# A two-layer graph network with residual layer norm: halves of the features in turn, three residual products set later, z and residual kept by partition

**Profile.** The page is one execution under the profiler, slowest core; times in us unless marked ns, Lnnn a source line. Parts: engine busy times, 40 slices in busy tenths (PEclk is TensorE's granted clock), DMA queues, the critical chain, the costliest instruction groups (busy, mean ns, idle before and its releaser), DMA issues. The chain is left out here.

```text
span 571.3 us, 6690 instructions
## 1 busy us (share of the span) xinstructions
PE 517.7 (91%) x2606; PEld 287.9 (50%) x2606; DVE 238.2 (42%) x541; ACT 170.2 (30%) x319; POOL 43.4 (8%) x40
## 2 busy tenths in 40 slices
PE   2867879999999899999998999999979999999995
PEld 2534445444444454454444544544646566666663
DVE  4672377453655455464444424100132155233232
ACT  1444653243233234322432343211131122111111
POOL 5510103000300020030000100010000000000000
PEclk9997799999999999999999999999989999999998
DMA  6761044005430300130021001200427933212111
GB/s 149 132 154 37 16 175 204 2 18 179 144 147 27 82 8 0 39 79 0 10 64 36 0 1 48 61 10 10 112 60 163 419 79 90 59 45 55 45 46 36
DMA packets 28170, 43.44 MB, mean 76 GB/s; under 512 B 3240, under 2 KB 26645, under 8 KB 27367
## 3 DMA queue, kind: packets, MB, share of 16 engines
q1 hardware_dynamic: 26183, 41.53, 24.9%
q0 software_dynamic: 896, 0.90, 0.7%
q10 hardware_dynamic: 1056, 0.53, 0.3%
HBM read 24.85 MB, written 18.10 MB: 75 GB/s over the span
## 5 line engine op out<-in xcount | busy, mean ns | idle before, releaser
L1137 PE MATMUL bank<-counts 128*128 128x500 f32 (+2 forms) x426 | 192.1, 584 | 8.2 <-DVE counts L762 4.8
L740 DVE TENSOR_TENSOR work<-work 128x1024 f16<-128x1024 f16 (+4 forms) x164 | 110.5, 721 | 111.2 <-PE bank L1137 111.2
L1137 PE MATMUL bank<-counts,parts 125*128 125x500 f16 (+1 forms) x700 | 144.9, 351 | 5.5 <-ACT counts L1031 3.6
L1137 PE MATMUL bank<-parts,counts 125*125 125x512 f16 x625 | 137.8, 384 | 2.7 <-DVE parts L747 2.7
L1031 ACT CAST counts<-bank 128x500 f16<-128x500 f32 (+1 forms) x157 | 90.0, 577 | 118.6 <-PE bank L1137 118.5
L1137 PEld LDWEIGHTS bank<-parts,counts 125*125 125x125 f16 x625 | 86.0, 138 | 54.1 <-issue 3.2
L1137 PEld LDWEIGHTS bank<-counts 128*128 128x128 f32 (+1 forms) x426 | 73.2, 192 | 67.7 <-issue 56.8
L1137 PEld LDWEIGHTS bank<-counts,parts 125*128 125x128 f16 x700 | 61.2, 97 | 58.8 <-ACT counts L1031 4.3
L1137 PEld LDWEIGHTS bank<-work 128*128 128x128 f16 x625 | 48.9, 100 | 58.6 <-issue 44.7
L1137 PE MATMUL bank<-work 128*128 128x125 f16 x625 | 62.4, 223 | 2.5 <-issue 2.4
L962 DVE SCALAR_TENSOR_TENSOR work<-bank,udegree,work 125x256 f32<-125x256 f32 x25 | 12.1, 483 | 76.7 <-PE bank L1137 57.1
(11 more groups left out here) (104 smaller groups left out, 213.6 us busy)
## 6 DMA issues: line engine op xcount, KB each, us to landing
counts_strips<-counts SPq DMA_DIRECT2D x2, 3125.0 KB, 13.6
counts<-counts_strips SPq DMA_DIRECT2D x1, 6250.0 KB, 22.2
z_rows<-counts SPq DMA_DIRECT2D x25, 120.0 KB
work<-z_rows SPq DMA_DIRECT2D x5, 600.0 KB
work<-residual_rows SPq DMA_DIRECT2D x25, 120.0 KB
out_dram<-work SPq DMA_DIRECT2D x25, 120.0 KB
xs<-in_x SPq DMA_DIRECT2D x6, 480.0 KB
residual_rows<-xs SPq DMA_DIRECT2D x6, 480.0 KB
```

The source lines that it names most:

```text
L740: return V.tensor_tensor(hot[:, at % 2, 0:pairs, :, 0:r], each, mine, ALU.is_equal)
L1137: return M.matmul(o, a, b, start=start, stop=stop)
```

**Timings so far.**

- time: 575.7 us (574.27 to 577.16, three runs)
- profiled execution: 573.21 us, span 571.3 us
- TensorE busy: 517.7 us (91%)
- VectorE, ScalarE, GpSimd busy: 238.2, 170.2, 43.4 us
- mean granted TensorE clock: 0.979
- two reloads of z on the chain that ended last: 5.86 and 6.84 us
- DMA: 43.44 MB in 28,170 packets, 26,645 of them under 2 KB

**Task.**

```python
def sage_conv(x, edge_index, Wl, bl, Wr):          # 53,125 edges, 3,125 nodes
    src, dst = edge_index[0], edge_index[1]
    agg = segment_sum(x[src], dst, num_segments=N_NODES)
    cnt = segment_sum(ones, dst, num_segments=N_NODES)
    agg = agg / jnp.maximum(cnt, 1.0)[:, None]
    return agg @ Wl.T + bl + x @ Wr.T

h = relu(sage_conv(x, edge_index, W1l, b1l, W1r))   # 256 -> 512
out = sage_conv(h, edge_index, W2l, b2l, W2r)       # 512 -> 256
return layernorm(x + out)                           # over the 256 features, eps 1e-5
```

**Modification.**

- In steps 1 to 6 the sums of feature half 0 are made for all 25 tiles before those of half 1, and VectorE scales half 0 while half 1 is summed. Step 0 keeps its order.
- The last three tiles to be projected give z alone (256 columns). Their residual products are three blocks between the steps of the z scale; VectorE adds them after the split of the first chunk of z, and their stores stand ahead of the reload of chunk 3.
- z and the residual lie in DRAM as [125, 25, 256], so a partition's rows are contiguous.
- VectorE joins the next rows before the one-hot batches that stood ahead of them.
- The degrees of strip 1 are summed in step 0 and not at the end of the head; step 0 turns the rows of strip 2 two tiles later.
- The budget over which windows are spread is 2 us smaller in steps 0 to 4.

```diff
-    z_dram = nc.dram_tensor("z_rows", [N, D], fp32, kind="Internal").ap()
-    r_dram = nc.dram_tensor("residual_rows", [N, D], fp32, kind="Internal").ap()
+    z_dram = nc.dram_tensor("z_rows", [T, ST, D], fp32, kind="Internal").ap()
+    r_dram = nc.dram_tensor("residual_rows", [T, ST, D], fp32, kind="Internal").ap()
...
+        LATER = [(NFULL - 1, TPS - 2), (NFULL - 1, TPS - 1), (NFULL, 0)]
+        LATER_BANK = (6, 7, 5)
+        NOW = ST - len(LATER)
...
-            return plan + [("W", k) for k in range(made, WPS)] + [("G", 1)]
+            return plan + [("W", k) for k in range(made, WPS)]
...
                 pieces.append(("A", t, 0.86 * weight))
+                if s and t == 17:
+                    pieces.append(("F", 0, 0.0))
...
                 if build and s + 2 < NG:
-                    if t == 6:
+                    if s == 0 and t == 5:
+                        pieces.append(("G", 1, 0.3))
+                    if t == (6 if s else 8):
                         pieces.append(("R", s + 2, 0.3))
...
-            pieces.append(("F", 0, 0.0))
+            pieces += [("F", k, 0.0) for k in (range(FT) if s == 0 else (1,))]
...
             lead = 2.0
+            if s < NFULL - 1:
+                total -= 2.0
...
-                    sprayed(z_out[:, n % 2, :], z_dram[s * SB + n * T:s * SB + (n + 1) * T, :], z_stored[n % 2], True)
-                sp.wait_ge(r_added, s * TPS + tiles)
-                sprayed(xs_of(s)[:, 0:tiles, :], node_rows(r_dram, s * SB, tiles), r_stored, True)
+                    sprayed(z_out[:, n % 2, :], z_dram[:, s * TPS + n, :], z_stored[n % 2], True)
+                if s < NFULL - 1:
+                    sp.wait_ge(r_added, s * TPS + tiles)
+                    sprayed(xs, r_dram[:, s * TPS:(s + 1) * TPS, :], r_stored, True)
+                elif s == NFULL - 1:
+                    sp.wait_ge(r_added, NOW)
+                    sprayed(xs[:, 0:TPS - 2, :], r_dram[:, s * TPS:NOW, :], r_stored, True)
...
             def load_z(c):
-                sprayed(z_in[c % 2], node_rows(z_dram, c * XC * T, XC), z_loaded[c % 2])
+                sprayed(z_in[c % 2], z_dram[:, c * XC:(c + 1) * XC, :], z_loaded[c % 2])
...
             for c in range(2, NSPLIT):
                 sp.wait_ge(low_ready, NSPLIT + c)
                 load_z(c)
+                if c == 2:
+                    sp.wait_ge(r_added, ST)
+                    for s, n in LATER:
+                        sprayed(xs_of(s)[:, n, :], r_dram[:, s * TPS + n, :], r_stored, True)
...
-                sprayed(y[:, q % TPS, :], r_dram[a:a + T, :], res_in[q % TPS])
+                sprayed(y[:, q % TPS, :], r_dram[:, s * TPS + n, :], res_in[q % TPS])
...
-            def take_sums(s):
+            def take_sums(s, k):
...
-                for k in range(FT):
-                    V.scalar_tensor_tensor(out=aggT[:, k, 0:cols], in0=bank[AGG[k]][:, 0:cols], scalar=scale[:, 2:3],
-                                           in1=inverse[:, 0:cols], op0=ALU.mult, op1=ALU.mult).then_inc(agg_ready, 1)
+                V.scalar_tensor_tensor(out=aggT[:, k, 0:cols], in0=bank[AGG[k]][:, 0:cols], scalar=scale[:, 2:3],
+                                       in1=inverse[:, 0:cols], op0=ALU.mult, op1=ALU.mult).then_inc(agg_ready, 1)
...
+                if (s, n) in LATER:
+                    largest.then_inc(zmax_taken, 1)
+                    return
...
+                    if what == "R":
+                        join_rows(n)
                     if what in "RGFHZ":
                         while made < min(passed + 2, batches):
                             hot_batch(s + 1, made)
                             made += 1
                     if what == "R":
-                        join_rows(n)
                         take_slots(n)
...
                 if c == 0:
                     low_part(z_in[0][0:T, 1:XC, :], 1, XC - 1, 1)
+                    for i, (s, n) in enumerate(LATER):
+                        dve.wait_ge(later_summed, i + 1)
+                        here = xs_of(s)[0:T, n, :]
+                        V.tensor_tensor(here, bank[LATER_BANK[i]][0:T, 0:D], here, ALU.add).then_inc(r_added, 1)
...
-                        elif n == 0:
-                            pe.wait_ge(r_added, s * TPS - 1)
-                            for t in range(3):
-                                sum_part(s, t, 0, build)
-                        elif n == 1:
-                            pe.wait_ge(r_added, s * TPS)
-                            for t in range(3):
-                                sum_part(s, t, 1, build)
-                        elif n >= 3:
-                            for k in range(FT):
-                                ins = sum_part(s, n, k, build)
-                        if n == ST - 1:
-                            ins.then_inc(agg_summed, 1)
+                                if n == ST - 1:
+                                    ins.then_inc(agg_summed, 1)
+                        else:
+                            for unit in (2 * n, 2 * n + 1):
+                                k, t = unit // ST, unit % ST
+                                if t == 0 and s == NFULL:
+                                    pe.wait_ge(zmax_taken, k + 1)
+                                elif t == 0:
+                                    pe.wait_ge(r_added, s * TPS - 1 + k)
+                                ins = sum_part(s, t, k, build)
+                                if t == ST - 1:
+                                    ins.then_inc(agg_summed, 1)
...
+                        wide = D if (s, n) in LATER else 2 * D
                         for m in range(half * HT // 2, (half + 1) * HT // 2):
-                            ins = mm(bank[ZR[n % 2]][0:T, :], hT[:, m, n * T:(n + 1) * T], w2T[:, m, :],
+                            ins = mm(bank[ZR[n % 2]][0:T, 0:wide], hT[:, m, n * T:(n + 1) * T], w2T[:, m, 0:wide],
                                      m == 0, m == HT - 1)
...
+            def sum_later(i):
+                _, n = LATER[i]
+                _, w2T = split_weights(weights_later)
+                for m in range(HT):
+                    ins = mm(bank[LATER_BANK[i]][0:T, 0:D], hT[:, m, n * T:(n + 1) * T], w2T[:, m, D:2 * D],
+                             m == 0, m == HT - 1)
+                ins.then_inc(later_summed, 1)
+
+            sum_later(0)
             turn_maxima(1)
+            sum_later(1)
             spread_scale(1)
+            sum_later(2)
```

More of the change, by code:

```diff
@@ L275, in bass_sage_resnorm @@
         r_added = sem("r_added")
+        zmax_taken = sem("zmax_taken")
+        later_summed = sem("later_summed")
         b2_added = sem("b2_added")
@@ L495, in step @@
                     sp.wait_ge(early_out[1], 16)
-                    sp.wait_ge(agg_summed, 2)
+                    sp.wait_ge(agg_summed, 2 * FT)
                     sp.wait_ge(w_stored, 16)
@@ L525, in _ @@
                 sp.wait_ge(all_stored, NPANE)
-                sp.wait_ge(rdegree_ready, 2 + NG)
+                sp.wait_ge(rdegree_ready, 1 + NG)
                 sp.dma_start(work, wT_dram).then_inc(w_back, 16)
@@ L550, in load_res @@
                 s, n = ORDER[q]
-                a = node_of(s, n)
-                sprayed(y[:, q % TPS, :], r_dram[a:a + T, :], res_in[q % TPS])
-            sp.wait_ge(r_stored, 32 * NG)
+                sprayed(y[:, q % TPS, :], r_dram[:, s * TPS + n, :], res_in[q % TPS])
+            sp.wait_ge(r_stored, 32 * (NFULL + len(LATER)))
             for q in range(TPS):
@@ L749, in low_part @@
                     in1=parts[0:T, t0:t0 + n, 0:D], op0=ALU.mult, op1=ALU.subtract).then_inc(low_ready, 1)
-            def take_sums(s):
+            def take_sums(s, k):
                 _, cols = tiles_of(s)
[L754 to L760, removed]
-                for k in range(FT):
-                    V.scalar_tensor_tensor(out=aggT[:, k, 0:cols], in0=bank[AGG[k]][:, 0:cols], scalar=scale[:, 2:3],
-                                           in1=inverse[:, 0:cols], op0=ALU.mult, op1=ALU.mult).then_inc(agg_ready, 1)
+                dve.wait_ge(agg_summed, s * FT + k + 1)
+                if k == 0:
+                    dve.wait_ge(inverse_ready, s + 1)
+                    if s == 0:
+                        dve.wait_ge(early_out[0], 16)
+                        dve.wait_ge(unscale_ready, 1)
+                    else:
+                        dve.wait_ge(h_summed, s * HT)
+                V.scalar_tensor_tensor(out=aggT[:, k, 0:cols], in0=bank[AGG[k]][:, 0:cols], scalar=scale[:, 2:3],
+                                       in1=inverse[:, 0:cols], op0=ALU.mult, op1=ALU.mult).then_inc(agg_ready, 1)
             def join_hidden(s, m):
@@ L780, in take_outputs @@
                 dve.wait_ge(z_copied, s * TPS + n + 1)
-                V.tensor_reduce(zmax[0:T, s * TPS + n:s * TPS + n + 1], b[0:T, 0:D], AX.X, ALU.max,
-                                apply_absolute_value=True)
```

(22 more changed lines are left out.)

**Effect.** Run time went down by 4.4%.

The kernel takes 549.4 us (547.29 to 554.05, four runs) against 575.02 us before (four runs too): a ratio of 0.956, 95% interval 0.9492 to 0.9627. The profiled execution, the fastest of the four, has a span of 545.4 us, 25.9 us less than before.

The account below looks back on a forecast made before the run. The prediction took TensorE to bound the kernel where the change acts; savings of 5 + 3 + 2.5 + 2 + 3.5 + 2 = 18 us, 16.5 us net, gave 559 us, range 554 to 567 us.

Parts of the forecast that it names:

- the window budget: Start of the next step's aggregate: waits 3.6 us for the last count window; earlier windows save 2.5 us.
- The joins: Inside the steps: turning the next rows waits 6.1 us for VectorE, five times; joining rows earlier saves 5 us.
- The halves: Inside the steps: hidden sums wait 4.8 us for the scaled aggregate, four times; scaling feature half 0 early saves 3 us.
- The degrees out of the head: In the head: the second strip's degrees wait 2.3 us; leaving it saves 2 us and some tenths at the inverse degrees.
- The later residual products: Between last projection and first output product: half of three tiles' projection columns moves there, saving 3.5 us net.
- The reload of z: At the output products: reloading z in pieces of 5 KB instead of 1 KB lands it earlier, saving 2 us.
- The deduction: Whole kernel: new waits likely take back some of the 18 us sum, leaving 16.5 us net.

**Why the prediction was wrong.**

The direction was right and the size was not: the prediction gave 559 us, 554 to 567, and the kernel takes 549.4 us. It stated the mechanism rightly (waits inside the steps go, and products move into the wait of the z scale), but mis-sized the terms.

**The main cause of the measured gain is in steps 0 to 4.** A step from one strip's first sum to the next lasts 49.37 us instead of 53.14 us, where TensorE had three waits in each: for the joined rows, for the scaled sums, and for the last count window. Steps 1 to 4 alone save 14.3 of the 25.9 us, step 0 another 2.2. Put back one at a time, the joins behind the one-hot batches cost 6.5 us in these steps, the full window budget about 8 us, and the two halves of the features summed together 2.7 us (1.0 of it in steps 5 and 6).

**The step that failed most is the window budget.** The prediction gave "a budget 2 us smaller" 2.5 us, for the wait for the last window. With the full budget put back alone, the kernel took 556.28 us instead of 549.4, and steps 1 to 4 were longer by 5.9 us and step 0 by 3.8 us. Of these 3.8 us some 1.6 us are a fall of TensorE's clock in that execution and 2.2 us the waits, so the budget is worth about 8 us by the steps (6.9 us by the medians of the whole time). Two things were missed.
- The smaller budget moves a window between the last sum and the first hidden product too, and so covers the wait for the scaled sums, which the prediction gave to the halves alone. That wait was 1.18 us before; with the halves put back and the small budget kept it was 0.17 us. In step 0, where the order of the halves did not change, it fell from 1.27 to 0.27 us, and with the full budget it was 1.27 us again.
- The list of waits was under-read. It gives the wait for the last window 3.6 us in four places; a fifth one, 1.00 us before strip 2's first sums, stands in the same list as "issue". Together they are 4.6 us, not 3.6.

**The joins** were given 5 of 6.1 listed us. Put back alone they cost 6.5 us, for 5.4 us of listed waiting. A wait costs TensorE its listed idle time and about 0.2 us more. The timeline before the change shows it at the last four sums ahead of step 1's first hidden product:

```profile
161.44 1.01 PE L1137 MATMUL bank<-counts,parts 125*128 125x500 f16 x4
163.62 1.94 PE L1137 MATMUL bank<-counts 128*128 128x500 f32 x4 [1.18 <-DVE counts L762]
```

Four such sums with no wait behind them need 0.84 us to the next start (four others began at 160.36 us, and the next products at 161.20), so this wait cost 1.34 us, and it was listed at 1.18. The three waits of a step are listed at 1.05 + 1.18 + 0.97 = 3.20 us, and 3.77 us went. The likely reason is that the listed idle time begins at the end of the last product, 1.01 us after the start of the four, where the next product could have started at 0.84; the profile models these ends, so the reason is argued and not shown. By the Trainium skill, page "TensorE: Matmul & The Clock Gate", section "Step-by-step: what each phase is for", a product's drain overlaps the next one's fill. With a wait between the two there is nothing to overlap. "Single matmul latency" there puts what a lone product takes beyond its columns at about 175 ns, and the 0.16 to 0.22 us of these traces agree with it in size.

**The halves** were given 3 us, and with them put back alone steps 1 to 6 and the scale are 2.7 us longer. The size is right, the place is not: 0.5 us in each of steps 1 to 3, where the budget already covers most of the wait that the prediction priced, and 0.84 us in step 6, where they also let the last strip start without its wait for a bank (0.9 us before, not priced).

**The degrees out of the head** were given 2 us and brought nothing that the whole time shows: with them put back the kernel took 549.5 us. The trace has 0.6 us for them. VectorE sets the start of step 0: it has the low parts of x, 4.47 us, ahead of the first one-hots of strip 1. TensorE uses those at 86.5 us (86.9 before), and the waits of 2.3 and 0.9 us ahead of them became ones of 1.35 and 2.1 us.

**The later residual products** were given 3.5 us. Steps 5 and 6 with the scale save 5.4 us, and 1.0 us of it goes with the halves, so 4.4 us is left. The three blocks fit the gap better than thought: the last projection ends and the first output product starts 5.6 us apart instead of 4.6, for 5.2 us of work moved in. This part was not run by itself.

**The reload of z** was given 2 us, and the output products take 2.7 us less. But the reason was half wrong: the excess over 135.2 us has two causes, and the prediction named one. All of it was put down to z that came late, while TensorE also ran its first output products at half clock after the idle scale steps. With the old layout and the clock at 1.00 they took 137.65 us, with the new layout and the clock fallen 137.4, with the old layout and the clock fallen 139.1, with the new layout and the clock at 1.00 136.45: the two share the gain. These are single executions, and stretches of the last kind spread from 135.94 to 136.93 us, so the shares are rough.

**The deduction** of 1.5 us for new waits, and the cuts from the listed waits in each term, had no row behind them. In steps 0 to 4 and at the start of strip 6 what was listed went nearly whole; of the waits for z 1.75 of 2.7 us went. Against that stand 3.5 us of new waits, 1.35 us in the head and 2.1 us in step 0, which took back what the degrees were to bring.

**What to carry to other kernels.**

Price the removal of a wait of a nearly saturated TensorE at its whole listed idle time and some 0.2 us more, and gather a recurring wait from the timeline at every place where it must recur, since the list can file one of them under "issue". An edit that shifts filler work can cover every wait on its way, not only the one it was meant for; take such edits back one by one and look at what the others still cover. A piece moved away from a point that another engine sets gains little: here 0.6 us of the 2.3 us that were listed.

**What the runs showed of the hardware.**

Idle time that seems free can cost clock behind it. In the kernel before, TensorE did about 0.8 us of work in the 4.6 us of the scale steps, the granted clock fell to 0.50, and the first 80 output products took 19.94 us, where 80 at the later pace take 17.3. With the gap filled by work that had to be done anyway, the clock stayed at 1.00. So it was in every profile: it fell to 0.50 in both without the later residual products in the gap, and stayed at 1.00 in all six with them. The Trainium skill says in "TensorE: Matmul & The Clock Gate", section "What's actually happening", that the half clock is the idle state and activity releases it; the trace agrees, with 0.50 after the nearly idle scale steps and 1.00 from 432 us on, with the output products running.

The same can befall step 0, where the wait of 2.1 us is. In the kernel after it did not; in the one with z and the residual by rows it did. This is its windows table:

```profile
87.00:88.00 1.00, 0.57 (x5) 0.55 (x6) 1.00 (x3) 0.00 (x0) 0.00 (x0) 0.71 0.94 400
88.00:89.00 1.00, 1.00 (x4) 0.30 (x2) 0.57 (x1) 0.58 (x1) 0.00 (x0) 0.50 1.35 575
...
90.00:91.00 1.00, 1.00 (x5) 0.35 (x3) 0.00 (x0) 0.00 (x0) 0.00 (x0) 0.59 1.11 475
```

Its step 0 lasts 53.93 us instead of 52.31. The clock fell there too in the profiles with the halves together and with the full budget, and not in those with the joins behind or the degrees in the head. With the halves together step 0 lasts 53.94 us, 1.6 us longer as well, though neither edit touches step 0. So the 1.6 us most likely differ from one execution to another; no kernel was profiled twice to show it. Step 0 is a poor place to read a part's worth.
